# A reordered opening: the filter first, the up weights split as they land, wide butterflies on VectorE

### What does this kernel compute?

```python
# A: x @ in_proj.T + bias, short convolution of 3 taps, then
k = _filter_k(...)            # three sines of small matmuls, a matmul, times decay
v = irfft(rfft(v * x1) * rfft(k)) + (v * x1) * filter_bias
x = layernorm(x + (v * x0) @ out_proj_w.T + out_proj_b)
# B:
hidden = silu(x @ W1.T) * (x @ W3.T)
x = layernorm(x + fwht(hidden) @ W2.T)
# C: attention, R: top-6 routing to 64 experts
```

### Which lines change?

The filter's first matmul and VectorE's first argument wait for the mlp constants only; the decay has a semaphore of its own, waited for at the taps. In the first turn VectorE's convolution parts become steps of their own (A.c0 to A.c2), each placed one filter step later than the input product it follows. ScalarE makes both high halves of the up weights in F.6; VectorE makes the first low half in F.6, ahead of the copies of the spectrum (F.4), and the second in F.7. GpSimd's bias for the last 14 tiles moves into F.7, behind the second spectrum product and ahead of the norm of batch 0. The three butterfly stages of W2 move from GpSimd to VectorE (F.8, at the end of the first turn) as two wide operations per stage, where GpSimd had 14 narrower ones in all. The Hadamard product and its copy back, now by ScalarE, become F.9, behind B.up3 of the second turn.

```diff
--- before.py
+++ after.py
@@ -227,6 +227,7 @@
 
         s_mat, s_filt, s_conv, s_u, s_wout, s_x, s_xT, s_w2l, s_wc = (sem("s_" + n) for n in (
             "mat", "filt", "conv", "u", "wout", "x", "xT", "w2l", "wc"))
+        s_decay = sem("s_decay")
         s_wb = [sem("s_w1"), sem("s_w3")]
         s_zero, s_sent, s_wex = sem("s_zero"), sem("s_sent"), sem("s_wex")
         s_wexs = sem("s_wexs")
@@ -296,15 +297,16 @@
 
 
 
-        ORDER = """R.ln1 A.u0 B.up0 R.ln2 C.qv A.u1 B.up1 R.tr A.u2 R.logit B.up2 B.up3 C.q A.vT B.up4
+        ORDER = """R.ln1 A.u0 A.c0 B.up0 R.ln2 C.qv A.u1 A.c1 B.up1 R.tr A.u2 A.c2 R.logit B.up2 B.up3 C.q A.vT B.up4
                    B.up5 A.real C.qt A.imag S.send B.up6 C.s0 B.up7 C.s1 A.mix C.p0 C.s2 R.route B.down0 B.down1
                    A.back R.pos C.p1 R.slot A.out C.s3 C.p2 C.p3 A.ln1 A.ln2 B.down2 C.den B.down3 B.ln1 C.spread
                    B.ln2 A.tr R.copy C.out0 C.out1 C.square B.tr""".split()
 
 
 
-        FIRST = """F.0 A.u0 F.1 F.2 A.u1 F.3 A.u2 A.vT F.4 A.real F.5 F.6 A.imag A.mix A.back A.out A.ln1
-                   A.ln2 A.tr F.7""".split()
+        FIRST = """F.0 A.u0 F.1 A.c0 A.u1 F.2 A.c1 A.u2 F.3 A.c2 A.vT A.real F.6 F.4 F.5 A.imag A.mix F.7 A.back A.out
+                   A.ln1 A.ln2 A.tr F.8""".split()
+        SECOND = [step for at_turn in ORDER for step in (at_turn,) + (("F.9",) if at_turn == "B.up3" else ())]
         LAST_BUT_ONE = """R.ln1 B.up0 R.ln2 C.qv B.up1 R.tr B.up2 R.logit B.up3 S.send C.q B.up4 C.qt B.up5
                           B.up6 C.s0 C.s1 C.p0 C.s2 R.route B.up7 B.down0 B.down1 R.pos C.p1 R.slot C.s3 C.p2 C.p3
                           C.den B.down2 B.down3 C.spread B.ln1 R.copy C.out0 C.out1 B.ln2 C.square
@@ -325,7 +327,7 @@
             turn(0, None, None, None, None, FIRST)
             if after_first:
                 after_first()
-            turn(1, 0, None, None)
+            turn(1, 0, None, None, None, SECOND)
             turn(2, 1, 0, None)
             turn(3, 2, 1, 0)
             with eng.Fori(4, NB) as i:
@@ -354,7 +356,7 @@
         @block.sync
         def _(sp):
             sp.dma_start(mlp_sb, mlp).then_inc(s_filt, 16)
-            sp.dma_start(decay_sb[:, :, :], decay).then_inc(s_filt, 16)
+            sp.dma_start(decay_sb[:, :, :], decay).then_inc(s_decay, 16)
             sp.dma_start(ident_sb[:, :], ident_in).then_inc(s_mat, 16)
             sp.dma_start(mats_sb[:, :, :], mats).then_inc(s_mat, 16)
             sp.dma_start(w2_sb[:, :, :], w2).then_inc(s_w2l, 16)
@@ -411,9 +413,17 @@
                 act.wait_ge(i_dve, 6 * (k + 1))
                 nc.scalar.activation(hf, arg, ACT.Sin).then_inc(i_act, 1)
 
-            def w13_upper(q):
-                act.wait_ge(s_wb[q], 16)
-                nc.scalar.activation(w13hi[:, q, :, :], w13raw[:, q, :, :], ACT.Copy).then_inc(i_w13hi, 1)
+            def w13_upper():
+                for q in range(2):
+                    act.wait_ge(s_wb[q], 16)
+                    nc.scalar.activation(w13hi[:, q, :, :], w13raw[:, q, :, :], ACT.Copy).then_inc(i_w13hi, 1)
+
+            def w2_back():
+
+                for q in range(HT // 2):
+                    act.wait_ge(i_w2pe, q + 1)
+                    last = nc.scalar.activation(w2_sb[:, 2 * q:2 * q + 2, :], halves(bank[4 + q]), ACT.Copy)
+                last.then_inc(i_w2done, 1)
 
             act.wait_ge(i_bias2, 3)
 
@@ -541,7 +551,8 @@
                      **{f"H.{r}": lambda _, r=r: h_act(r) for r in range(ROUNDS)},
                      **{f"B.up{h}": lambda b, h=h: b_th(b, h) for h in range(HT)},
                      **{f"C.s{n}": lambda b, n=n: c_exp(b, n) for n in range(4)}}
-            steps.update({f"F.{6 + q}": lambda _, q=q: w13_upper(q) for q in range(2)})
+            steps["F.6"] = lambda _: w13_upper()
+            steps["F.9"] = lambda _: w2_back()
             layers(act, steps)
 
             def g_half(j):
@@ -590,7 +601,7 @@
             def f_pe(k):
 
                 if k == 0:
-                    pe.wait_ge(s_filt, 32)
+                    pe.wait_ge(s_filt, 16)
                     mm(bank[3][0:FO, 0:L], m0, pos_sb, start=True, stop=True).then_inc(i_pe, 1)
                 elif k < 3:
                     pe.wait_ge(i_act, k)
@@ -616,6 +627,9 @@
                 for q in range(HT // 2):
                     mm(bank[4 + q][:, :], mat["had"], w2_tmp[:, 2 * q:2 * q + 2, :].rearrange("p a d -> p (a d)"),
                        start=True, stop=True).then_inc(i_w2pe, 1)
+
+            def loaded():
+
                 pe.wait_ge(i_w13, 2)
                 pe.wait_ge(s_wc, 160)
                 pe.wait_ge(s_xT, 16)
@@ -859,7 +873,8 @@
                      **{f"B.up{h}": lambda b, h=h: b_up(b, h) for h in range(HT)},
                      **{f"C.s{n}": lambda b, n=n: c_s(b, n) for n in range(4)},
                      **{f"C.p{n}": lambda b, n=n: c_pv(b, n) for n in range(4)}}
-            layers(pe, steps, hadamard)
+            steps["F.9"] = lambda _: hadamard()
+            layers(pe, steps, loaded)
 
 
             def g_turn(j):
@@ -935,7 +950,7 @@
             V.tensor_tensor(bias2[:, :], bin_sb, sw[:, 2, :], ALU.mult).then_inc(i_bias2, 1)
             dve.wait_ge(i_bias2, 2)
             V.tensor_tensor(bias2[:, :], bias2[:, :], sbias, ALU.add).then_inc(i_bias2, 1)
-            dve.wait_ge(s_filt, 32)
+            dve.wait_ge(s_filt, 16)
             def f_argument(k):
                 dve.wait_ge(i_pe, k + 1)
                 setup.link(V.tensor_scalar(arg, bank[3][0:FO, 0:L], mb[:, k:k + 1], mb[:, 3:4], ALU.add, ALU.mult))
@@ -953,6 +968,7 @@
 
             def f_taps():
                 dve.wait_ge(i_pe, 4)
+                dve.wait_ge(s_decay, 16)
                 setup.link(V.tensor_tensor(taps[:, :, :], halves(bank[3]), decay_sb[:, :, :], ALU.mult))
                 setup.settle()
                 setup.link(V.tensor_tensor(taps[0:1, 0, :], taps[0:1, 0, :], fb, ALU.add))
@@ -971,12 +987,17 @@
                 V.tensor_tensor(w13lo[:, q, :, :], w13raw[:, q, :, :], w13hi[:, q, :, :].bitcast(F32), ALU.subtract)\
                     .then_inc(i_w13, 1)
 
-            def w2_back():
-
-                for q in range(HT // 2):
-                    dve.wait_ge(i_w2pe, q + 1)
-                    last = V.tensor_copy(w2_sb[:, 2 * q:2 * q + 2, :], halves(bank[4 + q]))
-                last.then_inc(i_w2done, 1)
+            def w2_across():
+
+                dve.wait_ge(s_w2l, 16)
+                src, dst = w2_sb, w2_tmp
+                for n, step in enumerate((1, 2, 4)):
+                    s = src[:, :, :].rearrange("p (o two i) d -> p o two (i d)", two=2, i=step)
+                    d = dst[:, :, :].rearrange("p (o two i) d -> p o two (i d)", two=2, i=step)
+                    V.tensor_tensor(d[:, :, 0, :], s[:, :, 0, :], s[:, :, 1, :], ALU.add).then_inc(i_w2, 1)
+                    V.tensor_tensor(d[:, :, 1, :], s[:, :, 0, :], s[:, :, 1, :], ALU.subtract).then_inc(i_w2, 1)
+                    dve.wait_ge(i_w2, 2 * n + 2)
+                    src, dst = dst, src
 
             chains = {k: Chain(dve, S[k.lower() + "_dve"]) for k in "ABCR"}
 
@@ -1261,15 +1282,16 @@
                 V.scalar_tensor_tensor(out=h, in0=gshared[:, :], scalar=0.5, in1=vshared[:, :],
                                        op0=ALU.mult, op1=ALU.mult).then_inc(S["h_h"], 1)
 
-            steps = {**f_steps, "A.u0": lambda b: a_conv(b, 0), "A.u1": lambda b: a_conv(b, 1),
-                     "A.u2": lambda b: a_conv(b, 2), "A.imag": a_Yr, "A.mix": a_Yi, "A.back": a_yx, "A.ln1": a_ln, "A.ln2": a_ln2,
+            steps = {**f_steps, "A.c0": lambda b: a_conv(b, 0), "A.c1": lambda b: a_conv(b, 1),
+                     "A.c2": lambda b: a_conv(b, 2), "A.imag": a_Yr, "A.mix": a_Yi, "A.back": a_yx, "A.ln1": a_ln, "A.ln2": a_ln2,
                      "A.tr": a_x1lo, "B.ln1": b_ln, "B.ln2": b_ln2, "C.qv": c_q, "C.q": c_split, "C.qt": c_ktc,
                      "C.p1": lambda b: c_y(b, 0), "C.p3": lambda b: c_y(b, 1), "C.den": c_rden,
                      "C.square": c_ln, "R.ln1": r_ln, "R.ln2": r_ln2, "R.route": c_route, "R.pos": c_slots, "R.slot": r_message,
                      **{f"H.{r}": lambda _, r=r: h_dve(r) for r in range(ROUNDS)},
                      **{f"B.up{h}": lambda b, h=h: b_h(b, h) for h in range(HT)}}
             steps.update({f"F.{6 + q}": lambda _, q=q: w13_rest(q) for q in range(2)})
-            layers(dve, steps, w2_back)
+            steps["F.8"] = lambda _: w2_across()
+            layers(dve, steps)
 
             def g_half(j):
 
@@ -1394,21 +1416,6 @@
                     last = Gp.tensor_tensor(out=xtok[:, t, :], in0=xtok[:, t, :], in1=bout[:, :], op=ALU.add)
                 last.then_inc(i_bout, 1)
 
-            def w2_across():
-
-                pool.wait_ge(s_w2l, 16)
-                src, dst = w2_sb, w2_tmp
-                for n, step in enumerate((1, 2, 4)):
-                    s = src[:, :, :].rearrange("p (o two i) d -> p o two i d", two=2, i=step)
```

(17 more changed lines are left out.)

### What does the profiler show before the change?

The page is one execution under the profiler, slowest core; times in us unless marked ns, Lnnn a source line. Parts: engine busy times, 40 slices in busy tenths (PEclk is TensorE's granted clock), DMA queues, the critical chain, the costliest instruction groups (busy, mean ns, idle before and its releaser), DMA issues. The chain is left out here.

```text
span 711.9 us, 10471 instructions
## 1 busy us (share of the span) xinstructions
PE 535.3 (75%) x3382; PEld 387.9 (54%) x3382; DVE 457.2 (64%) x1399; ACT 236.6 (33%) x463; POOL 337.8 (47%) x396
## 2 busy tenths in 40 slices
PE   3537888999999999999999997975633177670594
PEld 1325776767768668668668756643222155450362
DVE  3774655957987987987977977466424074550186
ACT  1211503525616615615616523522511043330000
POOL 2904303205115716716716717618463447777375
PEclk9568999999999999999999999896765587985698
DMA  9999930000000200200200200119000356652892
GB/s 346 355 274 319 385 121 1 0 1 1 1 1 0 81 17 0 87 8 0 89 6 0 85 0 7 59 47 355 25 12 4 111 167 203 214 180 103 353 406 74
DMA packets 46117, 80.08 MB, mean 113 GB/s; under 512 B 4438, under 2 KB 36258, under 8 KB 45568
## 3 DMA queue, kind: packets, MB, share of 16 engines
q1 hardware_dynamic: 35248, 57.14, 24.2%
q0 software_dynamic: 7680, 17.22, 6.8%
q10 hardware_dynamic: 3152, 5.26, 2.0%
HBM read 38.67 MB, written 45.68 MB: 118 GB/s over the span
## 5 line engine op out<-in xcount | busy, mean ns | idle before, releaser
L1476 POOL DMA_INDIRECT xdisp<-send,slots x96 | 99.1, 1032 | 31.1 <-issue 31.1
L492 ACT ACTIVATE store_c<-ps 128x1024 f32<-128x1024 f32 x64 | 61.3, 1025 | 58.3 <-PE ps L770 58.0
L1493 POOL DMA_INDIRECT routed<-mix_gy,mix_where x64 | 62.3, 973 | 34.6 <-issue 17.4
L713 PE MATMUL ps<-w_sb,hT 128*128 128x256 f32 x256 | 61.9, 392 | 2.2 <-DVE hT L1083 2.2
L702 PE MATMUL ps<-x1hi,w13hi 128*128 128x256 f32 x256 | 60.4, 317 | 3.3 <-DVE hT L1083 3.1
L1416 POOL TENSOR_TENSOR rstdA<-mvA,ln_eps 128x2 f32<-128x2 f32 x8 | 1.6, 195 | 127.7 <-DVE mvA L991 127.7
L1441 POOL TENSOR_TENSOR rs<-rs,mhalf 128x20 f32<-128x20 f32 x16 | 56.7, 3558 | 0.6
L713 PEld LDWEIGHTS ps<-w_sb,hT 128*128 128x128 f32 x256 | 48.1, 194 | 15.0 <-issue 5.0
L630 PE MATMUL ps<-xT,win 128*128 128x256 f32 (+1 forms) x192 | 53.4, 426 | 3.4 <-ACT uc L428 1.2
L873 PE MATMUL ps<-ident_sb,mix_gx 128*128 128x128 f32 x128 | 22.7, 335 | 42.4 <-DMA mix_gx<-xdisp 42.4
L702 PE MATMUL ps<-x1lo,w13hi 128*128 128x256 f32 x256 | 51.8, 284 | 0.0
(11 more groups left out here) (221 smaller groups left out, 1221.9 us busy)
## 6 DMA issues: line engine op xcount, KB each, us to landing
routed<-send SPq DMA_DIRECT2D x1, 12288.0 KB, 82.4
mix_wex<-routed SPq DMA_DIRECT2D x8, 1536.0 KB, 8.9
xdisp<-send SPq DMA_DIRECT2D x1, 8832.0 KB, 48.8
mix_gx<-xdisp SPq DMA_DIRECT2D x16, 552.0 KB, 4.5
mix_wex<-in_wexp SPq DMA_DIRECT2D x1, 6144.0 KB, 19.7
xtok<-in_x SPq DMA_DIRECT2D x1, 2048.0 KB, 17.8
w13raw<-in_w SPq DMA_DIRECT2D x2, 1024.0 KB, 20.8
out<-mix_lnE ACTq DMA_DIRECT2D x8, 256.0 KB, 2.2
```

What stands on the lines that cost most here:

```text
L492: nc.scalar.activation(prob[n % 2][:, 2 * p:2 * p + 2, :], ps[:, 3 + 2 * p:5 + 2 * p, :], ACT.Exp)\
L713: last = mm(halves(bank[1])[:, t, :], hT[:, h, t * P:(t + 1) * P], w2_sb[:, h, :], start=h == 0, stop=h == HT - 1)
L1476: Gp.indirect_dma_start(out=xdisp, out_offset=bass.IndirectOffsetOnAxis(ap=slots[:, t, k:k + 1], axis=0), in_=send[:, t, :], in_offset=Non ...
L1493: Gp.indirect_dma_start(out=routed, out_offset=bass.IndirectOffsetOnAxis(ap=where[:, j, i:i + 1], axis=0), in_=gy[:, j % YBUF, i, :], in_o ...
```

### How long did it take before?

| | us |
|---|---|
| time, median of 3 runs | 716.77 (714.07 to 717.84) |
| the profiled execution, its own time | 713.67 |
| its span | 711.9 |
| TensorE matmuls busy | 535.3 (75%) |
| VectorE busy | 457.2 (64%) |
| ScalarE busy | 236.6 (33%) |
| GpSimd busy | 337.8 (47%) |

### What did the forecast say?

Batch 0's chain through VectorE, ScalarE and TensorE sets the time: batch 1 starts 13 us earlier, less 5.5 to 7 given back in batch 1, about 7 us net, so 709.5 us, range 704.5 to 714.

### Faster or slower?

The edit saved 1.5% of the run time.

The changed kernel takes 704.95 us (median of 4 runs, 703.22 to 707.13) beside 716.17 us for the kernel before (4 runs, 714.07 to 717.84). The ratio is 0.9846, 95% interval 0.9805 to 0.9888: some 11 us faster. The span of the profiled execution went from 711.9 to 701.4 us.

What follows compares the result with a forecast made beforehand.

Steps and rivals of the forecast that it cites:

- The main mechanism: Batch 0's chain: second spectrum product ends near 41 us, some 12 us sooner; TensorE starts batch 1 13 us earlier.
- VectorE slow beside GpSimd: Opening, beside the narrow butterflies: 4.6 us goes away for one convolution part, an estimated 3 us for the third sine argument.
- The order: First turn on VectorE: the second sine argument no longer queues behind a convolution, about 3.6 us.
- The filter's wait for the decay: Opening of batch 0: the filter no longer waits for decay, about 1 us.
- The split of the up weights: Batch 0: splitting stays where it was, with the spectra copy now behind it; nothing won there.
- From the product to the start of batch 1: Product near 41 us, statistics at 49, adds until about 54; without the Hadamard product TensorE starts batch 1 near 56.
- some 4 us of waiting for GpSimd's adds: Ahead of batch 0's norm: VectorE has statistics at 49 us, GpSimd's 14 bias tiles last until about 54 us.
- the rival that the forecast named at 720 us: Batch 1: VectorE's 7 us backlog, Hadamard product and bias tiles eat the gain; slower by over 0.5%: 0.04.
- 2 us from the end of the adds to the start of batch 1: End of batch 0: adds until about 54 us, then normalizing and transposing; TensorE starts batch 1 near 56 us.
- What batch 1 gives back: Batch 1: 2 us of delay from the butterflies and 3.5 to 5 us for the Hadamard product, 5.5 to 7.
- The six butterflies: Start of batch 1: they hold VectorE for 7 us, mostly hidden behind up products; estimated 2 us of delay.
- The expert and final stages: Rest of the kernel after batch 1: shifts without change.

### Why was the prediction right in direction and short in size?

The forecast was 709.5 us with a range of 704.5 to 714; the kernel took 704.95 us, beside 716.17 us before. The gain was 11.2 us where some 7 were forecast. The main mechanism was forecast rightly; the steps below say which terms were off, and where two errors cancelled.

**The main cause.** The chain of batch 0 that ends in the second spectrum product ended 15.5 us earlier (37.76 us instead of 53.28), 11.45 us of that were left when the same product of batch 1 ended, and the rest of the kernel kept 10.7. The 15.5 us have two parts of like size: GpSimd no longer works beside VectorE in the opening, and the filter's arguments no longer queue behind convolutions on VectorE. With the narrow butterflies back on GpSimd the product ended 7.9 us later and the kernel took 710.5 us; with the butterflies moved off GpSimd in the old order it ended 8.85 us earlier than before. With VectorE's convolution parts back ahead of the sine arguments it ended 7.5 us later and the kernel took 711.4 us; with the whole old interleave of filter and convolution 6.5 us later and 712.1 us.

**VectorE slow beside GpSimd: right, and nearly in size.** The forecast had 7.6 us (4.6 for a convolution part and 3 for the third sine argument); the runs show 7.9 and 8.85. Rows of VectorE with two operands in SBUF go from 0.88 us to 2.78 or 3.31 and a 128x2048 subtraction from 2.29 us to 4.25 beside GpSimd, while the row that reads one operand from PSUM keeps its 0.68 us. The Trainium skill, in "SBUF — State Buffer", section "Who interferes with whom", says that VectorE and GpSimd share one pair of SBUF ports as an exclusive lock, that an instruction with two SBUF inputs takes it against a GpSimd instruction that reads SBUF, and that one with at most one such input, outside the two-port modes, does not. By that rule, the trace agrees on both kinds, and it also agrees that the lock works the other way: GpSimd's first add of 14, issued while VectorE's 2.28 us subtraction ran, took 2.71 us where the median is 0.72 us. The filter's short steps, which read one tile in SBUF, slow too (0.28 us to 0.75); in which mode they ran, no run here shows.

**The order: mis-sized, and the first step that failed.** The forecast counted the second sine argument's place in the queue (3.6 us). That was right: with VectorE's old order sine 2 started 3.4 us later than in the changed kernel (18.84 us against 15.44). But the gain of the order measured 6.5 to 7.5 us. The forecast missed that the same queue is met again at the third sine: the convolution that stands ahead of that argument waits for ScalarE's evictions, which stand behind the sine before. With the old order sine 3 started at 26.26 us instead of 19.46.

**The filter's wait for the decay: forecast 1 us, worth about nothing.** The first filter matmul did start 1.25 us earlier (4.59 us instead of 5.84), but the second stands, as before, behind TensorE's first input product, and that waited for its weights until 8.59 us (7.88 us before); the second filter matmul started at 12.31 us where it started at 11.59 before. In the old interleave, too, the product ended at 44.27 us with the new wait and the new place of the first half of the split, and at 44.43 us without either.

**The split of the up weights: nothing won for the product, as forecast, but the start of batch 1 rests on it.** Those two ends, 44.27 and 44.43 us, bear out that nothing was won for the product. What the forecast missed is the other of the two splits, the one that stood after batch 0's norm. It put the earlier start of batch 1 down to the Hadamard product's leaving alone, but the second low half ended at about the same time as that product before (68.99 and 69.02 us), and with the product gone TensorE waits for the low half: 5.39 us with only the down weights' path moved, 4.81 us with only the second half put back late in the changed kernel. In the latter the kernel took 705.7 us, not to be told from 704.95, because the 2.4 us lost by batch 1 shrank to 1.2 at batch 2 and 0.5 at the experts. So no worth in the whole time is shown for it.

**From the product to the start of batch 1: two errors that cancelled.** The forecast took off the Hadamard product's 5.05 us and put on some 4 us of waiting for GpSimd's adds. The stretch measured 15.8 us both before and after. The norm's first row to TensorE's start took 3.2 us instead of 6.35; the wait ahead of that row grew by 1.25 us (2.36 us where it was 1.11), and not by 4; and the statistics were ready 10.3 us after the product instead of 8.3, a term that the forecast did not have: the output product took 3.75 us instead of 1.97, at a granted clock of 0.50. The adds took 11.56 us and not 12.49, and the late statistics hid part of their wait. As an estimate from these rows, with the output product at 1.97 us VectorE would have waited about 4 us, as forecast, and batch 1 would have started no sooner, since the norm waits for the adds either way. The forecast also left 2 us from the end of the adds to the start of batch 1, where 4.15 us were measured (49.41 to 53.56 us), and before it had been 3.95 us from the last statistic to the end of the split of batch 0's output. That was luck: this error of 2 us made up for part of the 3.5 us by which the product came earlier than forecast.

**What the place of the adds buys.** With the adds of 14 tiles after the first turn TensorE started batch 1 0.5 us earlier, but the wide butterflies took 1.63 to 1.75 us instead of 1.22, and batch 1's spectrum product ended 6.1 us later, some 5 of it from this; the kernel took 708.9 us, some 4 us more, with intervals that just overlap. That is the rival that the forecast named at 720 us (adds beside VectorE in batch 1); it is real where the adds are not moved. With the down weights' path moved and nothing else, 8.85 us were won at the spectrum product, 6.2 were left as batch 1 started and 0.2 at its fourth up product: the wait for the low half, the adds beside VectorE and slow matmuls (3.78 us for the first eight instead of 1.99) took them, and with the Hadamard product still to come the kernel took 718.2 us beside 715.8. The share of each was not taken apart.

**What batch 1 gives back: too dear.** Forecast 5.5 to 7 us; measured 4.0 (15.5 to 11.45). The six butterflies cost 0.25 us of waiting instead of 2, as they ran at 1.22 us with no GpSimd beside them. The Hadamard product took 3.60 us, of which 1.2 came back as a wait for hidden tiles that was gone. One term was not in the forecast: TensorE's first input product of batch 1 took 1.5 us longer, at a granted clock of 0.50 from 50 to 55 us; before, the Hadamard product had stood in this place and run slowly (5.05 us).

The expert and final stages shifted without change to within a microsecond, as forecast.

### What carries over to other kernels?

Where two engines fight for SBUF, price a move by what runs beside the work in its new place as well as in its old one: the same butterflies were worth 8.85 us in the opening, and nothing at all with the adds and the weight split left where they were. In a chain that goes from engine to engine, look at every lap for the queue on the way, not at the first one. And when work that was last before a stage is taken away, look for the second last: here it stood right behind.

### What did the runs show of the hardware?

- **Two streams that hold each other up.** With 14 adds on GpSimd beside six wide operations of VectorE, both slow down: 1.22 us to at most 1.75 for 128x1024 on VectorE, and 16.46 us for the 14 adds, which took 11.56 us with one VectorE subtraction beside them and 9.58 us with none. The wide operations lose about 0.5 us each, less than one add (0.72 us). The filter's short steps lose as much each (0.28 to 0.75 us), and for them that is more than their own length.
- **The clock after a gap.** TensorE idled 9.9 us ahead of its first matmul at 37.91 us in the changed kernel. Its granted clock was 0.50, the level of 1.2 GHz, from 35 to 45 us, and the output product of batch 0 took 3.75 us where it took 1.97 us before at the higher level. The gap alone doesn't set this: before, TensorE had idled as long (10.08 us) ahead of the same matmuls, these were as slow (0.63 us a pair), and yet the clock was up again for the output product (0.83 from 55 to 60 us). Of the eight kernels of this case five show 3.72 to 3.75 us there and three 1.97 us; why, was not tried. The busy times and granted clocks of after:

```profile
30.00:35.00 5.00, 0.00 (x0) 0.00 (x0) 4.86 (x11) 0.21 (x1) 0.00 (x0) 0.79 1.12 297
35.00:40.00 5.00, 2.08 (x10) 2.12 (x11) 4.90 (x7) 0.00 (x0) 2.15 (x1) 0.50 1.11 290
40.00:45.00 5.00, 4.17 (x14) 3.46 (x14) 0.69 (x1) 0.00 (x0) 5.00 (x8) 0.50 1.11 285
45.00:50.00 5.00, 1.25 (x3) 0.43 (x2) 1.69 (x6) 0.00 (x0) 4.92 (x9) 0.84 1.13 292
50.00:55.00 5.00, 2.53 (x8) 1.91 (x9) 3.02 (x5) 0.60 (x1) 0.97 (x2) 0.50 1.14 276
```

The columns are the stretch and its length, then busy us (and instructions) of TensorE's matmuls, its weight loads, VectorE, ScalarE and GpSimd, the granted clock, the DMA share and GB/s. The first row has no TensorE work at all, the next two are slow though TensorE works again.
- **A loss that fades.** Between the spectrum products of batches 1 and 2 the changed kernel kept 11.3 of its 11.45 us of lead over the kernel before. With the second half of the up weights split late, half of 2.4 us of lag was gone over the same stretch; there the granted clock from 95 to 100 us was 1.00 beside 0.77 in the changed kernel. These are single traces, and what sets the clock in one execution was not tried.
